# Layer 0's query projection in token chunks, transposes in between, stores by unit, four mask tiles on ScalarE

## What was changed

The units go chunk by chunk: all 8 row tiles of chunk 0, then those of chunk 1, and so on. Only chunk 0 is transposed ahead; each other chunk is transposed after the third unit of the chunk before it. W_Q is loaded right behind the first chunk of x. High and low parts are kept in 8 slots of 512 columns and stored unit by unit. Counting starts behind unit 8 instead of 4, and the positions, keys and gathers come at units 22, 26 and 27 instead of 20, 24 and 25. Of the mask tiles, 2, 5, 8 and 11 are inverted and summed by ScalarE, the other nine by VectorE. GpSimd's work ahead of the units is unchanged in order.

```diff
@@ -303,13 +305,16 @@
     HALF = S // 2
     MASKS = [list(range(t, min(t + 3, KT - 1))) for t in range(0, KT - 1, 3)]
     PROJ, TURN, COUNT = 0, 2, 4
-    FIRST = 4
-    POS_AT, KEY_AT, GATHER_AT = FIRST + KT + 3, FIRST + KT + 7, FIRST + KT + 8
+    FIRST = 8
+    POS_AT, KEY_AT, GATHER_AT = FIRST + KT + 1, FIRST + KT + 5, FIRST + KT + 6
+    TURN_AT = 2
+    BY_ACT = [t for t in range(KT) if t % 3 == 2]
+    BY_DVE = [t for t in range(KT) if t % 3 != 2]
 
     x_loaded, wq_loaded = [sem(f"x_loaded{j}") for j in range(NC)], sem("wq_loaded")
     mask_loaded = [sem(f"mask_loaded{j}") for j in range(len(MASKS) + 1)]
     const_ready, act_cleared = sem("const_ready"), sem("act_cleared")
-    keep_ready = sem("keep_ready")
+    dve_keep, act_keep = sem("dve_keep"), sem("act_keep")
     count_done = sem("count_done")
     allm_ready = sem("allm_ready")
     stat_step, var_ready, rstd_ready = sem("stat_step"), sem("var_ready"), sem("rstd_ready")
@@ -320,24 +325,36 @@
     act_ready, pos_done, pos_step = sem("act_ready"), sem("pos_done"), sem("pos_step")
     number_ready, cleared, perm_ready, key_done, key_ready = sem("number_ready"), sem("cleared"), sem("perm_ready"), sem("key_done"), sem("key_ready")
 
+    def chunk_and_rows(u):
+
+        return u // M, u % M
+
+    def slot(part, u):
+        i = u % Q_SLOTS
+        return part[i // NC][:, i % NC * CHUNK:(i % NC + 1) * CHUNK]
+
     with nc.Block() as block:
         @block.sync
         def _(sp):
             for j in range(NC):
                 sp.dma_start(x[:, j * Q:(j + 1) * Q, :], tokens(a["x"])[:, j * Q:(j + 1) * Q, :]).then_inc(x_loaded[j], DMA)
-            sp.dma_start(wq[:], a["W_Q"].rearrange("(k p) n -> p k n", p=P)).then_inc(wq_loaded, DMA)
+                if j == 0:
+                    sp.dma_start(wq[:], a["W_Q"].rearrange("(k p) n -> p k n", p=P)).then_inc(wq_loaded, DMA)
             for j, ts in enumerate(MASKS):
                 rows = a["maskT"][ts[0] * P:(ts[-1] + 1) * P, :]
                 sp.dma_start(mask[:, ts[0]:ts[-1] + 1, :], rows.rearrange("(t p) q -> p t q", p=P)).then_inc(mask_loaded[j], DMA)
             sp.dma_start(mask[0:KLAST, KT - 1, :], a["maskT"][(KT - 1) * P:SK, :]).then_inc(mask_loaded[-1], DMA)
-            sp.wait_ge(xT_done, NC * KD)
-            for i, name in enumerate(("W_K", "W_V")):
-                sp.dma_start(kv.w[:, i], a[name].rearrange("(k p) n -> p k n", p=P)).then_inc(kv.loaded, DMA)
-            for m in range(M):
-                sp.wait_ge(q_lo, NC * (m + 1))
-                sp.wait_ge(q_hi, NC * (m + 1))
-                sp.dma_start(d.qh[m * P:(m + 1) * P, :], hi[m % 2][:]).then_inc(q_stored[m % 2], DMA)
-                sp.dma_start(d.ql[m * P:(m + 1) * P, :], lo[m % 2][:]).then_inc(q_stored[m % 2], DMA)
+            for u in range(UNITS):
+                ch, m = chunk_and_rows(u)
+                sp.wait_ge(q_lo, u + 1)
+                sp.wait_ge(q_hi, u + 1)
+                cols = slice(ch * CHUNK, (ch + 1) * CHUNK)
+                sp.dma_start(d.qh[m * P:(m + 1) * P, cols], slot(hi, u)).then_inc(q_stored[u % Q_SLOTS], DMA)
+                sp.dma_start(d.ql[m * P:(m + 1) * P, cols], slot(lo, u)).then_inc(q_stored[u % Q_SLOTS], DMA)
+                if u == (NC - 1) * M:
+                    sp.wait_ge(xT_done, NC * KD)
+                    for i, name in enumerate(("W_K", "W_V")):
+                        sp.dma_start(kv.w[:, i], a[name].rearrange("(k p) n -> p k n", p=P)).then_inc(kv.loaded, DMA)
 
         @block.gpsimd
         def _(pool):
@@ -372,69 +389,91 @@
                 if u == GATHER_AT:
                     pool.wait_ge(cleared, 2)
                     pool.wait_ge(key_ready, 1)
-                m, ch = u // NC, u % NC
                 pool.wait_ge(q_hi, u + 1)
                 pool.wait_ge(q_whole, u + 1)
-                cols = slice(ch * CHUNK, (ch + 1) * CHUNK)
-                nc.gpsimd.tensor_tensor(lo[m % 2][:, cols], whole[u % 2][:], hi[m % 2][:, cols], ALU.subtract).then_inc(q_lo, 1)
+                if u >= Q_SLOTS:
+                    pool.wait_ge(q_stored[u % Q_SLOTS], u // Q_SLOTS * 2 * DMA)
+                nc.gpsimd.tensor_tensor(slot(lo, u), whole[u % 2][:], slot(hi, u), ALU.subtract).then_inc(q_lo, 1)
                 if GATHER_AT <= u < GATHER_AT + PACKED_TILES:
                     gather(nc, kv.ctx, a["ctx"], kv.key, u - GATHER_AT, kv.ctx_loaded)
 
         @block.scalar
         def _(act_e):
-            for n in range(NC * KD):
-                act_e.wait_ge(xT_done, n + 1)
-                ch, k = n // KD, n % KD
-                nc.scalar.copy(xT[:, k, ch * CHUNK:(ch + 1) * CHUNK], psum[:, TURN + n % 2, :]).then_inc(xT_ready, 1)
+            def turned(ch):
+                for k in range(KD):
+                    n = ch * KD + k
+                    act_e.wait_ge(xT_done, n + 1)
+                    nc.scalar.copy(xT[:, k, ch * CHUNK:(ch + 1) * CHUNK], psum[:, TURN + n % 2, :]).then_inc(xT_ready, 1)
+
+            def keep_of(t):
+                r = key_rows(t)
+                act_e.wait_ge(mask_loaded[t // 3], DMA)
+                nc.scalar.activation(keep[0:r, t, :], mask[0:r, t, :], ACT.Copy, bias=1.0, scale=-1.0, accum_out=act2[0:r, t, 0:1]).then_inc(act_keep, 1)
+
+            turned(0)
+            act_e.wait_ge(act_cleared, 1)
             for u in range(UNITS):
-                m, ch = u // NC, u % NC
+                ch, m = chunk_and_rows(u)
                 act_e.wait_ge(q_done, u + 1)
-                if m >= 2 and ch == 0:
-                    act_e.wait_ge(q_stored[m % 2], m // 2 * 2 * DMA)
-                nc.scalar.copy(hi[m % 2][:, ch * CHUNK:(ch + 1) * CHUNK], psum[:, PROJ + u % 2, :]).then_inc(q_hi, 1)
+                if u >= Q_SLOTS:
+                    act_e.wait_ge(q_stored[u % Q_SLOTS], u // Q_SLOTS * 2 * DMA)
+                nc.scalar.copy(slot(hi, u), psum[:, PROJ + u % 2, :]).then_inc(q_hi, 1)
                 if u >= 2:
                     act_e.wait_ge(q_lo, u - 1)
                 nc.scalar.copy(whole[u % 2][:], psum[:, PROJ + u % 2, :]).then_inc(q_whole, 1)
+                if m == TURN_AT and ch + 1 < NC:
+                    turned(ch + 1)
+                if u + 2 - FIRST in BY_ACT:
+                    keep_of(u + 2 - FIRST)
 
         @block.vector
         def _(dve):
             V = nc.vector
             st = Steps(dve, stat_step)
 
-            for j in range(NC + 1):
-                if j < NC:
-                    ts = range(j * Q, (j + 1) * Q)
-                    dve.wait_ge(x_loaded[j], DMA)
-                    for t in ts:
-                        st(V.bn_stats(stats[:, t, :], x[:, t, :]))
-                    st.wait()
-                    for t in ts:
-                        st(V.bn_aggr(mv[:, t, :], stats[:, t, :]))
-                    st.wait()
-                    V.tensor_scalar(var[:, j * Q:(j + 1) * Q], mv[:, j * Q:(j + 1) * Q, 1], EPS, None, ALU.add).then_inc(var_ready, 1)
-                if j >= 1:
-                    dve.wait_ge(rstd_ready, j)
-                    for t in range((j - 1) * Q, j * Q):
-                        V.tensor_scalar(x[:, t, :], x[:, t, :], mv[:, t, 0:1], rstd[:, t:t + 1], ALU.subtract, ALU.mult).then_inc(xn_ready, 1)
+            def moments(j):
+                ts = range(j * Q, (j + 1) * Q)
+                dve.wait_ge(x_loaded[j], DMA)
+                for t in ts:
+                    st(V.bn_stats(stats[:, t, :], x[:, t, :]))
+                st.wait()
+                for t in ts:
+                    st(V.bn_aggr(mv[:, t, :], stats[:, t, :]))
+                st.wait()
+                V.tensor_scalar(var[:, j * Q:(j + 1) * Q], mv[:, j * Q:(j + 1) * Q, 1], EPS, None, ALU.add).then_inc(var_ready, 1)
+
+            def normalize(j):
+                dve.wait_ge(rstd_ready, j + 1)
+                for t in range(j * Q, (j + 1) * Q):
+                    V.tensor_scalar(x[:, t, :], x[:, t, :], mv[:, t, 0:1], rstd[:, t:t + 1], ALU.subtract, ALU.mult).then_inc(xn_ready, 1)
+
+            moments(0)
+            normalize(0)
+            for j in range(1, NC):
+                moments(j)
+                if j >= 2:
+                    normalize(j - 1)
+            normalize(NC - 1)
             dve.wait_ge(act_cleared, 1)
             dve.wait_ge(const_ready, 4)
-            for t in range(KT):
+            for t in BY_DVE:
                 r = key_rows(t)
                 dve.wait_ge(mask_loaded[t // 3], DMA)
                 for h in range(2):
                     cols = slice(h * HALF, (h + 1) * HALF)
                     V.tensor_tensor_reduce(keep[0:r, t, cols], c.ones_b[0:r, 0:1].broadcast_to([r, HALF]), mask[0:r, t, cols], 1.0, 0.0,
-                                           ALU.subtract, ALU.max, act2[0:r, t, h:h + 1]).then_inc(keep_ready, 1)
+                                           ALU.subtract, ALU.max, act2[0:r, t, h:h + 1]).then_inc(dve_keep, 1)
 
             ps = Steps(dve, pos_step)
             dve.wait_ge(count_done, 1)
```

(30 more changed lines are left out.)

## What the kernel has to compute

```python
# x: (1, 2048, 256)  ctx: (1, 1601, 256)  mask: (1, 2048, 1601) bool, True = masked out
x = x + _L0_xattn_ref(_layernorm(x), ctx, ctx, mask, W_Q, W_K, W_V, W_O)
    # q = Q @ W_Q -> 16 heads of 64; W_Q: (256, 1024)
    # scores = where(mask, -1e9, q k^T / 8); softmax; @ v; @ W_O
x = x + _L0_ffn_ref(_layernorm(x), ...)      # 8 experts, top 2
x = x + _L1_xattn_ref(_layernorm(x), ctx, ...)
x = x + _L1_ffn_ref(_layernorm(x), ...)      # 8 experts, top 1
```

## Where the time went without the edit

| what | us |
|---|---|
| measured, median of 3 | 1724.25 |
| the profiled execution's own time | 1725.46 |
| its span | 1723.7 |
| TensorE busy in the span | 1475.5 (86%) |
| first transposes of x on TensorE start | 10.22 |
| first projection starts | 20.18 |
| fifth unit's projection starts | 28.13 |
| last projection of the stage ends | 98.57 |
| last subtraction of GpSimd in the stage ends | 102.27 |
| first TensorE work of the next stage starts | 105.04 |

### Profiler output for the unedited kernel

One profiled execution on the slowest core, in us unless ns is written; L12 is line 12 of the kernel. 1 busy time (PEld: TensorE's weight loads), 2 busy tenths in 40 slices (PEclk: granted clock), 3 DMA queues, 4 the chain that ended last, 5 costly groups with the idle time before them and its releaser, 6 DMA issues. The chain is left out here.

```text
span 1723.7 us, 30194 instructions
## 1 busy us (share of the span) xinstructions
PE 1475.5 (86%) x9952; PEld 721.9 (42%) x9955; DVE 1083.7 (63%) x2501; ACT 905.4 (53%) x1904; POOL 596.0 (35%) x527
## 2 busy tenths in 40 slices
PE   6886999999988729999374899999999998729998
PEld 3333444444437716666241233333333333617776
DVE  8814555555543546676495999999999990611111
ACT  3352777777750003333021599999999998202221
POOL 7532999999971433333420000000000000431111
PEclk9987999999998859999686699999999999859999
DMA  6335222224509112111523000000000000422441
GB/s 224 121 125 168 85 85 84 84 85 141 144 2 342 51 65 59 53 57 37 174 62 87 18 2 17 18 18 2 18 18 2 1 2 7 175 102 85 142 151 59
DMA packets 95976, 136.71 MB, mean 79 GB/s; under 512 B 15695, under 2 KB 73942, under 8 KB 95454
## 3 DMA queue, kind: packets, MB, share of 16 engines
q1 hardware_dynamic: 89438, 121.11, 22.3%
q0 software_dynamic: 6400, 13.83, 2.3%
HBM read 78.96 MB, written 60.47 MB: 81 GB/s over the span
## 5 line engine op out<-in xcount | busy, mean ns | idle before, releaser
L2164 ACT ACTIVATE prob<-psum 128x512 f32<-128x512 f32 (+1 forms) x832 | 444.9, 595 | 83.8 <-PE psum L2254 71.3
L2202 DVE TENSOR_REDUCE mx<-psum 128x2 f32<-128x802 f32 x512 | 470.4, 985 | 23.1 <-PE psum L2238 22.0
L849 POOL TENSOR_SCALAR attention_room<-attention_room 128x416 f32<-128x416 f32 x256 | 333.5, 1323 | 61.7 <-DVE attention_room L883 61.7
L2268 PE MATMUL psum<-prob,big 128*32 128x256 f32 (+1 forms) x3328 | 266.4, 393 | 4.6 <-ACT accs L2158 4.6
L890 DVE CUSTOM_DVE_ANT_0 mask_area<-psum,mask_area 128x416 f32<-128x416 f32 x256 | 140.3, 586 | 123.2 <-PE psum L930 123.2
L2238 PE MATMUL psum<-k,q 48*128 48x401 f16 x1024 | 184.3, 355 | 31.6 <-DVE mx L2202 15.6
L2348 POOL IOTA x_and_y<- 128x16 f32 x1 | 0.2, 161 | 559.4 <-POOLq L2127 559.4
L859 ACT ACTIVATE attention_room<-mask_area,attention_room 128x416 f32<-128x416 f32 x256 | 162.1, 637 | 21.2 <-DVE attention_room L890 21.2
L2254 PE MATMUL psum<-q,k 49*128 49x512 f16 (+1 forms) x832 | 167.4, 387 | 0.0
L868 ACT COPY mask_area<-psum 128x512 f32<-128x512 f32 (+1 forms) x128 | 95.4, 745 | 91.6 <-PE psum L946 80.1
L915 PE MATMUL psum<-mask_area,attention_room 128*64 128x512 f32 (+1 forms) x512 | 139.0, 623 | 1.0 <-DVE big L877 1.0
(11 more groups left out here) (268 smaller groups left out, 2062.0 us busy)
## 6 DMA issues: line engine op xcount, KB each, us to landing
xbuf_d<-zeros SPq DMA_DIRECT2D x8, 2064.0 KB, 10.4
big<-in_w SPq DMA_DIRECT2D x16, 1024.0 KB, 9.3
w<-in_w SPq DMA_DIRECT2D x2, 4096.0 KB, 23.6
xbuf_d<-zeros SPq DMA_DIRECT2D x1, 6168.0 KB, 29.5
rows<-xbuf_d SPq DMA_DIRECT2D x8, 771.0 KB, 4.7
rows<-xbuf_d SPq DMA_DIRECT2D x40, 129.0 KB, 2.1
qh_d<-high SPq DMA_DIRECT2D x8, 512.0 KB, 2.7
ql_d<-low SPq DMA_DIRECT2D x8, 512.0 KB, 3.6
```

The lines of the kernel that those rows point to most:

```text
L849: nc.gpsimd.tensor_scalar(prob[u % TLAG][:, h, :], prob[u % TLAG][:, h, :], recip[:, u % TLAG, h:h + 1], None, ALU.mult).then_inc(scaled, 1)
L2164: nc.scalar.activation(prob[0:r, i % NP, :], psum[0:r, SCORE + i % SCORE_PLACES, :], ACT.Exp, scale=DK1 ** -0.5).then_inc(exp_done, 1)
L2202: V.tensor_reduce(out, psum[:, place(n):place(n) + G0, 0:MAX_BLOCK], AX.X, ALU.max).then_inc(max_free, 1)
L2268: mm = T.matmul(psum[s * VW:(s + 1) * VW, ACC, cols], vS[0:r, t, h * VW:(h + 1) * VW], prob[0:r, (n * SUB + s) % NP, cols], start=(t == 0 ...
```

## A guess before measuring

GpSimd's unmoved fill delays unit 4 and the last count (76.2 against 64.4 us); the chain and gathers behind end the stage. +11.8 - 2.3 + 1.5, about +11 of 1724, taken as 10.5: 1734.8 us, range 1727.5 to 1740.

## Measured

Change in run time: +0.23%.

The change makes the kernel slower by 0.23%: median 1728.26 us (1724.46 to 1733.12) against 1724.19 us (1721.26 to 1726.96), 20 runs each, ratio 1.0023 with a 95% interval of 1.0016 to 1.0031. That is 4.1 us, where 10.5 us were forecast; the time lies inside the stated range of 1727.5 to 1740.

What follows compares the result with a forecast made beforehand.

Steps and rivals of the forecast that it cites:

- the earlier start of the projection is not kept: First 105 us: projection starts near 12 us instead of 20.18, but unit 4 waits for GpSimd's first subtraction behind its 6.92 us fill.
- the sum, +11.0 us to the stage's last subtraction: First 105 us: later last count +11.8, two fewer subtractions -2.3, lower clock +1.5; net about +11 us.
- start of unit 4: TensorE's fifth projection unit: starts near 30.5 us instead of 28.1, with GpSimd free about 1.6 us later.
- the two turns still to be done: TensorE before the last count: two turns of 1.9 us each, 3.8 in all, which before were over by then.
- held by GpSimd 1.5: Units 4 to 7: contended subtractions at 2.0 us each against 1.71 us a unit lose another 1.5 us.
- low clock 1.5: TensorE's long idle time near 20 to 30 us should bring a lower granted clock for some units: +1.5 us.
- last count to key list: Chain from the last count to the list of keys: 20.7 us, unchanged, with the gathers behind it ending the stage.
- key list to last subtraction: Stage's end, behind the key list: two fewer subtractions follow, -2.3 us.
- GpSimd was free for unit 0: GpSimd ahead of its first subtraction: free about 1.6 us later, near 27.8 us, after one more normalisation.
- ScalarE's share of the mask tiles brings little: Counts: what ScalarE takes from VectorE removes only some 3 us of their waits, already in the sum.

## Afterwards

### Why the prediction was half right

**The direction and its cause were right.** The prediction said that the earlier start of the projection is not kept, because GpSimd's fill ahead of its subtractions stays where it is. The changed kernel takes 1728.3 us against 1724.2 for that reason. Projection starts at 12.28 us instead of 20.18, but two whole copies in SBUF and two areas of PSUM hold only four units, and TensorE then waits 7.05 us until GpSimd has ended a fill of 6.92 us and made its first subtraction. With the fill put between later subtractions that wait is gone, and the same new order takes 1721.3 us, 7 us less than with the fill ahead, and 0.2% less than the kernel before. This is the main cause. The old order doesn't pay for the fill: with the fill taken away from the start of the kernel before, VectorE took up the counts at 64.49 us instead of 64.45.

**Why a wait turns into a loss, as far as it is known.** When unit 4 starts, the new order has done four units and two of the four turns; the old one had by then done four units and all turns, and started unit 4 1.3 us earlier. The five units behind the wait are slow, 10.7 to 11.3 us instead of 8.6. The counts start four units later, which is 6.8 us. So VectorE takes up the counts at 73.9 to 74.5 us instead of 64.45, the key list is done at 91.8 to 93.4 instead of 85.2, and the gathers behind it end the stage. The late start of the counts isn't shown to be the loss, though. With the counts begun four units earlier the key list came at 85.3 us, as before the change, but the kernel took 1728.9 us, no less: TensorE's own projections then ended the stage, at 102.5 us instead of 98.6.

**The step that failed is the size of the sum, +11.0 us to the stage's last subtraction.** Measured are +5.8 and +2.0 us, in two traces of the changed kernel. Term by term, in us:

| term | predicted | trace with +5.8 | trace with +2.0 |
|---|---|---|---|
| start of unit 4 | 30.5 | 29.4 | 29.4 |
| the two turns still to be done | 3.8 | 1.8 | 1.8 |
| more for the units behind the wait, than 1.71 each (held by GpSimd 1.5, low clock 1.5) | 3.0 | 2.7 | 2.2 |
| last count to key list | 20.7 | 19.0 | 17.9 |
| key list to last subtraction (17.1 before, less 2.3 for two fewer subtractions) | 14.8 | 14.7 | 12.5 |

- A turn was taken at 1.9 us, as it stood in the trace before. There each turn waits for ScalarE to free its two PSUM areas, or for VectorE's normalised tiles. Between projections a turn adds 0.88 us.
- GpSimd was free for unit 0 at 27.47 us, 0.3 earlier than predicted, and its first subtraction let ScalarE go 1.2 us later, not 2.0.
- The chain from the counts to the key list was said to be unchanged. It isn't a constant, because VectorE's operations in it are held up by GpSimd's subtractions, and which of them meet depends on where TensorE stands. A short operation of VectorE in this chain that fell beside a subtraction took 0.9 to 1.1 us instead of about 0.2: two did in the trace before, one in the trace with +5.8 and two in that with +2.0. In the last the 13 selections took 7.03 us instead of 8.83.
- The low clock behind the wait was put at 1.5 us on top of GpSimd's hold. With the wait filled by extra matmuls and the clock full, the five units still took 10.2 us, so it cost 0.5 to 1.1: GpSimd held those units at 2 us each anyhow. Behind the key matmuls the clock was low in the trace before and in that with +5.8, and not in that with +2.0, where the subtractions left over began 1.5 us sooner after them.

**That ScalarE's share of the mask tiles brings little was right, but not for the reason given.** It was said to remove some 3 us of the counts' waits for VectorE. In the trace before, these waits were 1.01, 0.49 and 0.48 us, 2.0 in all. In the new order VectorE stands idle for 23 us before the last count, more than the 16.8 us that the four tiles would take it, so by this estimate the later counts alone would have removed them. No run left the handover out.

**What isn't settled.** The later stages scatter by themselves: from the next stage's first work to the end, eight traces of seven kernels give 1614.8 to 1621.2 us. A difference of 1 or 2 us between two kernels of this study is therefore read from the stage's own end and not from one span, and that end itself moved by 3.8 us between two executions of one kernel. The kernel with 15 extra matmuls was 7 us slower in time with only 3.5 us in this stage; why is open. So is why the first three units of the changed kernel took 7.3 and 7.9 us in its two traces and not 5.1; the wait behind them hides it.

### What to carry to other kernels

Before an engine is given its work earlier, follow the ring that work goes round, and look at what each engine in it does at that moment: here GpSimd's fixed preamble decided when the fifth unit could start, and in the new order moving it gained 7 us, where the reordering with it left in place lost 4. A free stretch on GpSimd is only free if VectorE isn't doing work that contends with it. And when one trace of the changed kernel shows less difference than the median, trace it again before explaining the rest.

### What the runs showed of the hardware

A fill on GpSimd stops some VectorE operations and not others. The inversions of the mask (two operands in SBUF) took 1.21 us beside the fill and 2.16 us beside a subtraction. VectorE's timeline of the changed kernel across the fill's end at 27.47:

```profile
26.42 1.21 DVE L464 CUSTOM_DVE_ANT_0 big<-ones_b,mask_area 128x1024 bf16<-128x1024 bf16 x1
...
27.57 2.16 DVE L464 CUSTOM_DVE_ANT_0 big<-ones_b,mask_area 128x1024 bf16<-128x1024 bf16 x1
```

The selections (one tensor operand, f32 to bf16) took 8.83 us beside four subtractions, 7.03 with fewer of them, and 15.57 with the fill among them. The view by source line gives the shortest, the median and the longest of the 13 in ns, first for the kernel before, then for the same kernel with the fill behind unit 24:

```profile
L451 DVE TENSOR_SCALAR mask_area<-iota,posm x13: 473/476/1376, 73.8 to 82.1; 128x512 bf16<-128x512 f32 x12, 65x512 bf16<-65x512 f32 x1
```

```profile
L452 DVE TENSOR_SCALAR mask_area<-iota,posm x13: 468/480/7219, 73.8 to 88.9; 128x512 bf16<-128x512 f32 x12, 65x512 bf16<-65x512 f32 x1
```

One selection of some 0.47 us took 7.22 beside a fill of 7.20. The Trainium skill, "SBUF — State Buffer", section "Who interferes with whom", says that a VectorE instruction with two SBUF inputs contends with a GpSimd instruction that reads SBUF and not with one that only writes it. It says further that an instruction in a 2-port mode, which a tensor_scalar can enter, contends with GpSimd, and that whichever of the two issues first blocks the other for its whole length. The numbers above agree with both halves: the fill only writes.

The same kernel on the same inputs began the next stage at 106.6 us in one execution and at 110.4 in another. The two differ in where the granted clock fell: in the first, 0.83 from 80 to 90 us and 1.00 from 90 to 100; in the second the other way round.

```profile
80.00:90.00 10.00, 10.00 (x69) 4.89 (x70) 8.13 (x20) 4.28 (x8) 3.54 (x3) 0.83 0.25 80
90.00:100.00 10.00, 8.88 (x28) 3.73 (x24) 1.47 (x5) 5.32 (x11) 7.21 (x7) 1.00 0.97 332
```

```profile
80.00:90.00 10.00, 7.21 (x18) 3.03 (x18) 9.46 (x21) 4.29 (x8) 5.20 (x5) 1.00 0.35 101
90.00:100.00 10.00, 8.92 (x66) 4.66 (x67) 1.69 (x7) 2.62 (x5) 2.82 (x4) 0.83 0.78 273
```

A clock of 0.83 in a stretch is a mean of its two levels, 2.4 and 1.2 GHz. Ahead of both falls TensorE had waited 2.7 us for VectorE, and in the second for 3.3 us more. What makes it fall early in the one execution and late in the other isn't shown.
